# Another order of signs, units, turns and one load between the last two heads and the last stage

## The chip, the cores and the metric

One Trainium2 chip; the kernel runs on one of its cores. The metric is the time of one execution in microseconds (us), measured on the device. Engines are called TensorE (PE), VectorE (DVE), ScalarE (ACT), GpSimd (POOL) and SyncE (SP), as in the profile.

## What is computed

Two layers over a graph of 4096 nodes with 512 features, each of the form x = x + f(relu(layernorm(x)), adj). The first is a masked attention. The second, which the change touches, is a graph attention with 8 heads of width 64, followed by a small network:

```python
Wh = jnp.einsum('nf,hfd->hnd', x, W)
e_src = jnp.einsum('hnd,hd->hn', Wh, a1)
e_dst = jnp.einsum('hnd,hd->hn', Wh, a2)
e = jax.nn.leaky_relu(e_src[:, :, None] + e_dst[:, None, :], ALPHA)
e = jnp.where(adj[None] > 0, e, NEG)
att = jax.nn.softmax(e, axis=-1)
h = jax.nn.elu(jnp.einsum('hnm,hmd->hnd', att, Wh))
enc = jnp.transpose(h, (1, 0, 2)).reshape(x.shape[0], -1)
out = jax.nn.relu(enc @ W1.T + b1)
out = jax.nn.relu(out @ W2.T + b2)
out = jax.nn.relu(out @ W3.T + b3)
out = out @ W4.T + b4
```

## The kernel before

The graph attention (`graph_attention`) takes the nodes in 8 blocks of 512 (BLOCKS) and the heads in two groups of four (GROUPS, GROUP). Since the leaky relu has two slopes, each edge belongs to one of two sums by the sign of e_src + e_dst. For one head of one block there are 8 chunks (CHUNKS) of 4 tiles of 128 neighbours:

- ScalarE (`gates`, L1354) takes the sign for each tile of a chunk, four or three instructions; VectorE does the missing one (`compare`, L1383).
- VectorE makes two masks, the cells of the chunk: `below` (L1394, gate AND edges) and `above` (L1400, edges XOR lower).
- TensorE (`chunk`, L1512) multiplies both masks with the features, 16 pairs of matmuls, into four banks of PSUM. Even heads use banks 0 to 3, odd heads 4 to 7.
- VectorE (`combine`, steps 0 to 7, L1409 to L1435) reads the sums of head h between the cells of head h + 1, and after the last head `correct` ends the block; GpSimd stores it to `enc_dram`.

The masks lie in a ring of eight slots, one head's worth, so ScalarE may run up to one head ahead of VectorE, and VectorE one head ahead of TensorE.

The last stage (`mlp`) works on blocks of 512 nodes as well. It loads a block of enc and x1 (SP's queue), applies elu in four instructions, turns the block with 16 fp32 transposes (`turn`, L1649, four tiles of four), splits each turned tile into two fp16 halves (`high_turned` on ScalarE, L1713; `low_turned` on VectorE, L1759), and runs four layers (L1655, L1668) with relus on ScalarE (L1719, L1720) and the low halves on VectorE (L1765). The elu is `signs` on VectorE (neg = min(enc, 0), L1749), `exp_neg` on ScalarE (exp of neg, L1707, and relu of enc, L1708) and `elu` on VectorE (L1753). All blocks share one buffer neg. `turned`, `turn_high`, `turn_low`, `elu_done`, `neg_done` and `exp_done` are the semaphores between them.

`step(i)` of each engine holds layers 1 to 3 of block i, the turns of block i + 1, the elu of block i + 2 and layer 4 of block i - 1. In front of step(0) stands a seam written out by hand. Each engine executes its own list strictly in the order in which it is written. The last stage's constants, buffers for enc and weights lie where nothing of the last heads is read any more; block 0's enc has a place of its own in `words`, and block 1's lies over the features of head 0. The seam, in each engine's order:

- ScalarE: gates of heads 0 to 2 of the last block; exp_neg(0); gates of head 3; exp_neg(1); the high halves of block 0's four tiles; step(0).
- VectorE: cells of heads 0 to 2; signs(0); cells of head 3 (with head 2's sums between them); elu(0); signs(1); elu(1); the low halves of four tiles; the two reductions of head 3's sums (`last_steps(0, 2)`); step(0).
- TensorE: head 3's chunks 0 to 5; four turns of block 0; chunks 6 and 7; step(0).
- SP: block 0's enc (L1329); block 1's enc once head 0 is used (L1611); x1 of blocks 0 and 1 once head 3 is used (L1614); enc of block 2 after 4 turned tiles and of block 3 after 8 (L1611); then a loop.

In step(0), VectorE's `signs(2)` needs block 2's enc, and stands ahead of `low(0, 1)`, for which TensorE waits before its second layer.

Of the kernel before, what the change touches and what calls it, by code (L numbers as in the profile page):

```python
# [767 lines left out]
GROUP = 4  # L768
# [441 lines left out]
def graph_attention(nc, sems, block, made, d, psum, edge_dram, srow_dram, parts_dram, enc_dram, node, x_parts, words, mlp_in):  # L1210
# [8 lines left out]
    GROUPS = HEADS // GROUP  # L1219
# [4 lines left out]
    with nullcontext(made["stack"]) as ctx:  # L1224
# [120 lines left out]
        @block.scalar  # L1345
        def _(act):
            def gates(gr, b, h, p0, p1):
                for c in range(p0, p1):
                    n = head_number(gr, b, h) * CHUNKS + c
                    wait_alone(act, below_done, n + 1, sems.act)  # L1350
                    for a in range(CHUNK):
                        t = c * CHUNK + a
                        if BY_DVE.get(c) != a:
                            ins = nc.scalar.activation(gate[:, c % RING, a], s_row[:, h % 2], ACT.Sign, scale=1.0,  # L1354
                                                       bias=node["gate_d"][:, t:t + 1, gr * GROUP + h])
                    ins.then_inc(gate_done, 1)

            def heads(gr, b, h1, h0=0):
                for h in range(h0, h1):
                    act.wait_ge(s_in[h % 2], ((gr * BLOCKS + b) * (GROUP // 2) + h // 2) * 16 + 16)  # L1360
                    gates(gr, b, h, 0, CHUNKS)

            act.sem_inc(below_done, RING)
            act.wait_ge(*made["gates"])
            act.wait_ge(*made["features"])
            for gr in range(GROUPS):
                if gr == GROUPS - 1:
                    constants.weights_high(act, mlp_views(words)[0], mlp_in)
                with act.Fori(0, BLOCKS - 1 if gr == GROUPS - 1 else BLOCKS) as b:
                    heads(gr, b, GROUP)  # L1370
            heads(GROUPS - 1, BLOCKS - 1, GROUP - 1)
            made["last_gates"] = lambda: heads(GROUPS - 1, BLOCKS - 1, GROUP, GROUP - 1)


        @block.vector
        def _(dve):
# [108 lines left out]
            for gr in range(GROUPS):  # L1485
# [2 lines left out]
                    constants.weights_low(dve, mlp_views(words)[0])  # L1488
                with dve.Fori(1, BLOCKS - 1 if gr == GROUPS - 1 else BLOCKS) as b:
                    heads(gr, b, (gr, b - 1, GROUP - 1))  # L1490
            heads(GROUPS - 1, BLOCKS - 1, (GROUPS - 1, BLOCKS - 2, GROUP - 1), GROUP - 1)
            made["last_cells"] = lambda: heads(GROUPS - 1, BLOCKS - 1, None, GROUP, GROUP - 1)
            def last_steps(k0, k1):

                for k in range(k0, k1):
# [7 lines left out]
        @block.tensor  # L1503
        def _(pe):
            def chunk(gr, b, h, c):

                n = head_number(gr, b, h) * CHUNKS + c
                slot, t = c % RING, c * CHUNK
                FIRST_COLS, SECOND_COLS = slice(0, 3 * COLS), slice(3 * COLS, 5 * COLS)

                def add(s, cols, stationary, x, tile, start, stop):
                    return nc.tensor.matmul(psum[:, h % 2 * SUBS + s, cols], stationary, x[:, h, tile].rearrange("p q c -> p (q c)"),  # L1512
                                            start=start, stop=stop, skip_group_check=True)

                pe.wait_ge(cells_done, n + 1)
                for a in range(CHUNK):
                    for s in range(SUBS):
                        i = slice(s * P, (s + 1) * P)
                        add(s, FIRST_COLS, upper[:, slot, a, i], x1, t + a, c == 0 and a == 0, False)
                        last = add(s, SECOND_COLS, lower[:, slot, a, i], x2, t + a, False, c == CHUNKS - 1 and a == CHUNK - 1)  # L1520
                last.then_inc(cells_used, 1)

            pe.sem_inc(head_step, 14)
            for done, value in (*made["products"], *made["parts"], made["columns"]):
                pe.wait_ge(done, value)
            for gr in range(GROUPS):

                for b in range(BLOCKS):
                    for h in range(GROUP):
                        if gr:  # L1530
                            pe.wait_ge(parts_in[h], 32)
                        pe.wait_ge(head_step, 14 + (head_number(gr, b, h) - 2) * 7 + 2)
                        for c in range(CHUNKS):
                            if (gr, b, h) != (GROUPS - 1, BLOCKS - 1, GROUP - 1) or c < CHUNKS - 2:
                                chunk(gr, b, h, c)
            made["last_chunks"] = lambda c0, c1: [chunk(GROUPS - 1, BLOCKS - 1, GROUP - 1, c) for c in range(c0, c1)]

# [10 lines left out]
def mlp(nc, sems, block, made, d, psum, x1_dram, enc_dram, words, mlp_in, x_parts):  # L1548
# [6 lines left out]
    with ExitStack() as ctx:  # L1555
# [49 lines left out]
        @block.sync  # L1605
        def _(sp):
            enc_stored, stored_before, stored_each = made["enc_stored"]

            def load_enc(b, par):
                sp.wait_ge(enc_stored, stored_before + (b + 1) * stored_each)  # L1610
                sp.dma_start(enc[par], enc_v[b]).then_inc(enc_in[par], 16)  # L1611

            def load_x1(b, par):
                sp.dma_start(x1[:, par], x1_v[b]).then_inc(x_in[par], 16)  # L1614

            def store(b, par, n_stored):
                wait_alone(sp, out_done, 2 + (b + 1) * SUBS, sems.sp)
                sp.dma_start(out_v[b], x1[:, par]).then_inc(out_stored[par], 16)
                sp.wait_ge(out_stored[par], n_stored * 16)

            sp.wait_ge(*made["first_head_used"])
            load_enc(1, 1)
            sp.wait_ge(*made["last_head_used"])
            for par in range(2):
                load_x1(par, par)
            for b in range(2):

                sp.wait_ge(turned, b * 4 + 4)
                load_enc(b + 2, b)
            with sp.Fori(1, BLOCKS // 2 - 1) as it:  # L1630
                for par in range(2):
                    b = it * 2 + par
                    sp.wait_ge(turned, b * 4 + 4)
                    load_enc(b + 2, par)
                    store(b - 2, par, it)
                    load_x1(b, par)
            for b in range(BLOCKS - 2, BLOCKS + 2):
                store(b - 2, b % 2, b // 2)
                if b < BLOCKS:
                    load_x1(b, b % 2)  # L1640

        @block.tensor
        def _(pe):
# [51 lines left out]
            FIRST = 0  # L1695
            pe.wait_ge(weights_in, 80)
            pe.wait_ge(*made["third_head_summed"])
            turn(0, 0, range(4))
            made["last_chunks"](6, 8)
            pe.wait_ge(weight_low, 4)  # L1700
            all_steps(pe, step)

        @block.scalar
        def _(act):
            def exp_neg(b, par):
                act.wait_ge(neg_done, b + 1)
                nc.scalar.activation(neg[:], neg[:], ACT.Exp).then_inc(exp_done, 1)  # L1707
                nc.scalar.activation(enc[par], enc[par], ACT.Relu).then_inc(exp_done, 1)  # L1708

            def high_turned(b, par, tiles):  # L1710
                for t in tiles:
                    act.wait_ge(turned, b * 4 + t + 1)
                    nc.scalar.copy(enc_t[par][:, 0, t, :], psum[:, t % 2, :]).then_inc(turn_high, 1)  # L1713

            def relu(i, k):

                dst, tile, bank = relus[k]
                act.wait_ge(layer_done, i * 5 + k + 1)
                nc.scalar.activation(dst[:, 0, tile], psum[:, bank, :], ACT.Relu, scale=1.0 / UP, bias=biases[:, k:k + 1])  # L1719
                nc.scalar.activation(full[:, k], psum[:, bank, :], ACT.Relu, scale=1.0 / UP, bias=biases[:, k:k + 1]).then_inc(relu_done, 1)  # L1720

            def step(i, par, half_i):
                for k in range(2):
                    if exists(i):
                        relu(i, k)
                    if exists(i + 1):
                        high_turned(i + 1, 1 - par, (2 * k, 2 * k + 1))
                if exists(i + 2):
                    exp_neg(i + 2, par)
                if exists(i):  # L1730
                    for k in range(2, 5):
                        relu(i, k)

            exp_neg(0, 0)
            made["last_gates"]()
            exp_neg(1, 1)
            act.wait_ge(constants_in, 32)
            act.wait_ge(*made["second_head_used"])
            high_turned(0, 0, range(4))
            all_steps(act, step)  # L1740

        @block.vector
        def _(dve):
# [53 lines left out]
            dve.sem_inc(out_done, 2)  # L1797
            dve.sem_inc(turn_low, 2)
            signs(0, 0, 1)
            made["last_cells"]()  # L1800
            elu(0, 0)
            signs(1, 1, 1)
            elu(1, 1)
            dve.wait_ge(*made["second_head_used"])
            low_turned(0, 0, range(4))
            made["last_steps"](0, 2)
            all_steps(dve, step)

# [86 lines left out]
```

## Time and profile before

| | |
|---|---|
| time, median of 3 runs | 3223.95 us (3220.3 to 3225.12) |
| the profiled execution | 3223.02 us |
| its span, first to last instruction | 3221.0 us |
| mean granted clock of TensorE | 0.970 |
| TensorE busy | 3051.8 us, 95% |
| VectorE busy | 2454.1 us, 76% |
| ScalarE busy | 2074.6 us, 64% |
| GpSimd busy | 267.3 us, 8% |
| L1512, both matmuls of the chunks | 1167.6 and 1167.2 us busy, 8192 each |

The profile is that of one execution. All times in rows are microseconds from the first instruction, durations ns where marked. The busy share is an average over stages that have different limits, so what a change in one place is worth is read from the instructions around that place. An instruction's idle time and its releaser stand in brackets behind it. The granted clock is given as a share of 2.4 GHz: 1.00 is 2.4 GHz and 0.50 is 1.2 GHz. Matmuls overlap, so the distance between starts is what a matmul costs.

### The profile page before, as it was taken

What the parts mean: (1) busy time and instruction counts of PE and PEld (TensorE: products, weight loads), DVE (VectorE), ACT (ScalarE), POOL (GpSimd) and SP (SyncE); (2) the same over time, 40 slices, a digit from 0 to 9 for tenths busy, and PEclk for the clock granted to TensorE, in tenths of its full rate; (3) what the DMA queues carried; (4) which work ended last, traced back from release to release, by engine and by line L of the source; (5) the groups of instructions that cost most, each with busy time, mean ns of one, the idle gap of its engine ahead of it and who ended that gap; (6) DMA issues with size and microseconds to landing.
All of it is one profiled execution on the core that took longest, in us unless ns stands there. A gap on an engine that the chain in (4) does not pass through costs nothing. (4 is left out here: it accounts for less than half of the span.)

```text
span 3221.0 us, 89256 instructions
## 1 busy us (share of the span) xinstructions
PE 3051.8 (95%) x29188; PEld 2391.1 (74%) x29188; DVE 2454.1 (76%) x4448; ACT 2074.6 (64%) x3270; POOL 267.3 (8%) x350
## 2 busy tenths in 40 slices
PE   7998599999999999999995989999999999999989
PEld 4445466666666666666643779999999999999944
DVE  3665788888888888888833788888888888888765
ACT  1454444544454444444414589999999999999665
POOL 0221000000000000000005340000000000000000
PEclk8999799999999999999997999999999999999989
DMA  4444313333333333333304241112115111112134
GB/s 146 154 155 111 68 62 77 79 81 81 78 85 85 85 85 85 85 85 85 72 16 127 69 127 51 54 54 64 47 51 186 51 48 47 53 55 62 46 139 155
DMA packets 205715, 269.01 MB, mean 84 GB/s; under 512 B 12192, under 2 KB 152736, under 8 KB 203232
## 3 DMA queue, kind: packets, MB, share of 16 engines
q1 hardware_dynamic: 195808, 224.37, 21.6%
q0 software_dynamic: 9728, 41.95, 7.4%
q8 instruction: 148, 2.42, 0.3%
q14 instruction: 31, 0.25, 0.0%
HBM read 271.20 MB, written 62.19 MB: 104 GB/s over the span
## 5 line engine op out<-in xcount | busy, mean ns | idle before, releaser
L1512 PE MATMUL psum<-x_parts,upper 128*128 128x195 bf16 x8192 | 1167.6, 248 | 14.5 <-DVE upper L1400 14.5
L1512 PE MATMUL psum<-x_parts,lower 128*128 128x130 f16 x8192 | 1167.2, 221 | 0.0
L1354 ACT ACTIVATE gate<-s_row,gate_d 128x512 int8<-128x512 f32 x1792 | 1100.0, 709 | 45.3 <-DMA s_row<-srow_dram 33.4
L1512 PEld LDWEIGHTS psum<-x_parts,upper 128*128 128x128 fp8e4 x8192 | 798.3, 97 | 16.3 <-issue 12.7
L1512 PEld LDWEIGHTS psum<-x_parts,lower 128*128 128x128 fp8e4 x8192 | 800.8, 98 | 0.1
L489 PE MATMUL psum<-h_t,g 128*128 128x256 f16 x6144 | 680.0, 274 | 47.9 <-DVE strip L551 34.9
L489 PEld LDWEIGHTS psum<-h_t,g 128*128 x6144 | 604.0, 98 | 124.5 <-issue 48.7
L504 PE MATMUL psum<-v,prob 128*128 (+1 forms) x1024 | 389.3, 380 | 0.0
L506 PE MATMUL psum<-v,prob 128*128 (+1 forms) x1024 | 389.2, 380 | 0.0
L505 PE MATMUL psum<-v,prob 128*128 (+1 forms) x1024 | 389.2, 380 | 0.0
L682 ACT ACTIVATE weight<-strip 128x512 f32 x256 | 161.3, 630 | 345.3 <-DVE strip L551 344.5
L1394 DVE TENSOR_TENSOR lower<-gate,edges 128x512 int32<-128x512 int32 x512 | 354.9, 693 | 34.2 <-ACT gate L1354 18.4
L1400 DVE TENSOR_TENSOR upper<-edges,lower 128x512 int32<-128x512 int32 x512 | 350.5, 685 | 0.0
L551 DVE SCALAR_TENSOR_TENSOR strip<-psum,c_all,adj 128x256 f32 (+1 forms) x512 | 223.4, 478 | 76.2 <-PE psum L489 53.7
L695 ACT ACTIVATE prob<-strip x256 | 161.0, 629 | 185.5 <-DVE strip L606 88.6
L610 DVE TENSOR_TENSOR prob<-weight,prob 128x512 f32 (+1 forms) x256 | 177.1, 692 | 128.0 <-ACT weight L698 128.0
L698 ACT ACTIVATE weight<-strip 128x512 f32 x256 | 160.7, 628 | 156.8 <-DVE mass L621 144.8
L606 DVE TENSOR_TENSOR strip<-strip,least 128x512 f32 (+1 forms) x256 | 173.8, 684 | 28.6 <-POOL least L713 28.6
L506 PEld LDWEIGHTS psum<-v,prob 128*128 (+1 forms) x1024 | 100.3, 98 | 121.7 <-issue 1.3
L504 PEld LDWEIGHTS psum<-v,prob 128*128 (+1 forms) x1024 | 101.8, 99 | 119.7 <-issue 1.1
L685 ACT ACTIVATE mark<-weight,bound 128x512 bf16<-128x512 f32 x256 | 184.9, 722 | 8.3
L505 PEld LDWEIGHTS psum<-v,prob 128*128 (+1 forms) x1024 | 100.3, 98 | 119.5 <-issue 1.1
(183 smaller groups left out, 2896.2 us busy)
## 6 DMA issues: line engine op xcount, KB each, us to landing
adj<-adjT SPq DMA_DIRECT2D x256, 256.0 KB, 2.6
edges<-edge_dram SPq DMA_DIRECT2D x64, 512.0 KB, 3.9
edge_dram<-adjT POOLq DMA_DIRECT2D x32, 512.0 KB, 11.5
s_row<-srow_dram SPq DMA_DIRECT2D x64, 256.0 KB, 3.4
key_t<-keyT SPq DMA_DIRECT2D x8, 1024.0 KB, 5.5
x_tile<-x SPq DMA_DIRECT2D x32, 256.0 KB, 3.1
value_t<-valueT SPq DMA_DIRECT2D x8, 1024.0 KB, 5.3
ht_dram<-h_stage SPq DMA_DIRECT2D x16, 512.0 KB, 2.9
```

The costliest lines, as they stand in the source:

```text
L489: last = nc.tensor.matmul(psum[:, bank, a * QB:(a + 1) * QB], key[kh], h_t[:, hh, t, :], start=first, stop=(t == T - 1 and kh == 1))
L504: nc.tensor.matmul(out, high, v[:, 0, jt, :], start=start, stop=False)
L505: nc.tensor.matmul(out, high, v[:, 1, jt, :], start=False, stop=False)
L506: last = nc.tensor.matmul(out, low, v[:, 0, jt, :], start=False, stop=stop)
L551: ins = nc.vector.scalar_tensor_tensor(out=strip[:, k * 2 + a, :], in0=psum[:, bank, a * QB:(a + 1) * QB], scalar=c_all[:, bass.ds(k * 2 + ...
L606: nc.vector.tensor_tensor(t, t, least[:, 1:2, :].broadcast_to([P, 2, QB]), ALU.add).then_inc(shifted, 1)
L610: nc.vector.tensor_tensor(prob[:, 1, bass.ds(k * 2, 2), :], weight[:], prob[:, 0, bass.ds(k * 2, 2), :], ALU.subtract).then_inc(low_done, 1)
L685: nc.scalar.activation(mark[:], weight[:], ACT.Relu, scale=-MARK, bias=bound[:, 0:1]).then_inc(mark_done, 1)
L1354: ins = nc.scalar.activation(gate[:, c % RING, a], s_row[:, h % 2], ACT.Sign, scale=1.0, bias=node["gate_d"][:, t:t + 1, gr * GROUP + h])
L1394: nc.vector.tensor_tensor(words_of(lower[:, slot]), words_of(gate[:, slot]), words_of(edges[:, t:t + CHUNK, :]), ALU.bitwise_and).then_inc ...
L1400: nc.vector.tensor_tensor(words_of(upper[:, slot]), words_of(edges[:, t:t + CHUNK, :]), words_of(lower[:, slot]), ALU.bitwise_xor).then_in ...
L1512: return nc.tensor.matmul(psum[:, h % 2 * SUBS + s, cols], stationary, x[:, h, tile].rearrange("p q c -> p (q c)"), start=start, stop=stop ...
```

## The change

It moves parts of the seam, and adds and removes no instruction:

- VectorE does signs(0) ahead of head 2's cells instead of behind them, and elu(0) and signs(1) between the cells of heads 2 and 3; elu(1) comes between the low halves of tiles 0, 1 and of tiles 2, 3.
- ScalarE does exp_neg(0) ahead of head 2's gates, and then the gates of both heads.
- TensorE turns tiles 0 and 1 after five chunks of the last head, tiles 2 and 3 after two more, and then does the last chunk.
- SP issues block 2's enc ahead of the x1 loads, as soon as 4 tiles are turned; block 3's stays behind them.

```diff
@@ ScalarE, graph_attention
-            heads(GROUPS - 1, BLOCKS - 1, GROUP - 1)
-            made["last_gates"] = lambda: heads(GROUPS - 1, BLOCKS - 1, GROUP, GROUP - 1)
+            heads(GROUPS - 1, BLOCKS - 1, GROUP - 2)
+            made["last_gates"] = lambda h: heads(GROUPS - 1, BLOCKS - 1, h + 1, h)
@@ VectorE, graph_attention
-            heads(GROUPS - 1, BLOCKS - 1, (GROUPS - 1, BLOCKS - 2, GROUP - 1), GROUP - 1)
-            made["last_cells"] = lambda: heads(GROUPS - 1, BLOCKS - 1, None, GROUP, GROUP - 1)
+            heads(GROUPS - 1, BLOCKS - 1, (GROUPS - 1, BLOCKS - 2, GROUP - 1), GROUP - 2)
+            made["last_cells"] = lambda h: heads(GROUPS - 1, BLOCKS - 1, None, h + 1, h)
@@ TensorE, graph_attention
-                            if (gr, b, h) != (GROUPS - 1, BLOCKS - 1, GROUP - 1) or c < CHUNKS - 2:
+                            if (gr, b, h) != (GROUPS - 1, BLOCKS - 1, GROUP - 1) or c < CHUNKS - 3:
@@ SP, mlp
             sp.wait_ge(*made["first_head_used"])
             load_enc(1, 1)
+            sp.wait_ge(turned, 4)
+            load_enc(2, 0)
             sp.wait_ge(*made["last_head_used"])
             for par in range(2):
                 load_x1(par, par)
-            for b in range(2):
-
-                sp.wait_ge(turned, b * 4 + 4)
-                load_enc(b + 2, b)
+            sp.wait_ge(turned, 8)
+            load_enc(3, 1)
@@ TensorE, mlp
-            turn(0, 0, range(4))
-            made["last_chunks"](6, 8)
+            turn(0, 0, (0, 1))
+            made["last_chunks"](5, 7)
+            turn(0, 0, (2, 3))
+            made["last_chunks"](7, 8)
@@ ScalarE, mlp
             exp_neg(0, 0)
-            made["last_gates"]()
+            made["last_gates"](2)
+            made["last_gates"](3)
             exp_neg(1, 1)
@@ VectorE, mlp
             signs(0, 0, 1)
-            made["last_cells"]()
+            made["last_cells"](2)
             elu(0, 0)
             signs(1, 1, 1)
+            made["last_cells"](3)
+            dve.wait_ge(*made["second_head_used"])
+            low_turned(0, 0, (0, 1))
             elu(1, 1)
-            dve.wait_ge(*made["second_head_used"])
-            low_turned(0, 0, range(4))
+            low_turned(0, 0, (2, 3))
             made["last_steps"](0, 2)
```

## Rows read from the trace of the kernel before

**Rows 1.** Busy time by window: start:end, us, engines, granted clock, DMA share, GB/s.
```profile
3004.00:3022.20 18.20, 18.20 (x260) 18.20 (x258) 14.64 (x28) 11.93 (x20) 0.00 (x0) 1.00 0.39 132
...
3107.00:3122.57 15.57, 15.57 (x82) 8.06 (x80) 11.46 (x16) 11.13 (x17) 0.00 (x0) 1.00 0.48 179
```

**Rows 2.** TensorE in order of time: start, us, line, operation, [idle before <-releaser].
```profile
3041.98 0.24 PE L1512 MATMUL psum<-x_parts,upper 128*128 128x195 bf16 x1 [1.74 <-DVE upper L1400]
...
3059.50 1.06 PE L1649 MATMUL psum<-words 128*128 128x128 f32 x8 [2.23 <-DVE words L1753]
...
3067.20 1.97 PE L1649 MATMUL psum<-words 128*128 128x128 f32 x8 [6.63 <-DVE x_parts L1759]
...
3074.81 0.60 PE L1655 MATMUL psum<-x_parts,w_half 128*128 128x512 f16 x2
...
3088.11 2.72 PE L1655 MATMUL psum<-x_parts,w_half 128*128 128x512 f16 x6 [6.21 <-DVE x_parts L1765]
3093.03 1.46 PE L1655 MATMUL psum<-x_parts,w_half 128*128 128x512 f16 x3 [2.21 <-DVE x_parts L1765]
```

**Rows 3.** Who waited for whom, 2980 to 3080: total us, times, longest.
```profile
PE psum L1512 <- DVE upper L1400: 2.8, 3, 1.7
```

**Rows 4.** ScalarE in order of time.
```profile
2991.33 24.60 ACT L1354 ACTIVATE gate<-s_row,gate_d 128x512 int8<-128x512 f32 x40
3032.52 1.91 ACT L1707 ACTIVATE neg<-neg 128x2048 f32<-128x2048 f32 x1 [16.58 <-DVE neg L1749]
...
3036.13 17.24 ACT L1354 ACTIVATE gate<-s_row,gate_d 128x512 int8<-128x512 f32 x28
3060.51 1.91 ACT L1707 ACTIVATE neg<-neg 128x2048 f32<-128x2048 f32 x1 [7.14 <-DVE neg L1749]
...
3082.22 1.07 ACT L1713 CAST x_parts<-psum 128x512 f16<-128x512 f32 x2
3087.39 1.91 ACT L1707 ACTIVATE neg<-neg 128x2048 f32<-128x2048 f32 x1 [4.11 <-DVE neg L1749]
```

**Rows 5.** VectorE in order of time.
```profile
3013.08 0.68 DVE L1394 TENSOR_TENSOR lower<-gate,edges 128x512 int32<-128x512 int32 x1
...
3014.91 0.68 DVE L1400 TENSOR_TENSOR upper<-edges,lower 128x512 int32<-128x512 int32 x1
...
3022.21 0.97 DVE L1409 TENSOR_REDUCE num<-psum 128x260 f32<-128x780 f32 x1 [2.98 <-PE psum L1512]
...
3031.26 1.22 DVE L1749 TENSOR_SCALAR neg<-words 128x2048 f32<-128x2048 f32 x1
...
3056.93 2.28 DVE L1753 SCALAR_TENSOR_TENSOR words<-neg,words 128x2048 f32<-128x2048 f32 x1
...
3079.51 1.28 DVE L1759 TENSOR_TENSOR x_parts<-psum,x_parts 128x512 f16<-128x512 f32 x2
3086.13 1.23 DVE L1749 TENSOR_SCALAR neg<-words 128x2048 f32<-128x2048 f32 x1 [5.35 <-DMA words<-enc_dram]
...
3104.07 1.21 DVE L1749 TENSOR_SCALAR neg<-x_parts 128x2048 f32<-128x2048 f32 x1
```

**Rows 6.** SP's issues in order of time.
```profile
3011.22 0.68 SPq L1329 DMA_DIRECT2D words<-enc_dram  x1
...
3075.00 0.92 SPq L1614 DMA_DIRECT2D x_parts<-x_dram  x2
3076.02 0.45 SPq L1611 DMA_DIRECT2D words<-enc_dram  x1
```

**Rows 7.** DMA issues, 3010 to 3022 (KB each, us to landing); then `words`, 2990 to 3130.
```profile
words<-enc_dram SPq DMA_DIRECT2D x1, 1024.0 KB, 6.3
...
DMA to landing us min/median/max: 5.3/6.3/10.0
```

**Rows 8.** Busy time by window, columns as in rows 1.
```profile
3061.50:3071.50 10.00, 4.30 (x27) 4.10 (x28) 4.87 (x5) 4.85 (x6) 0.00 (x0) 0.50 0.01 2
3085.50:3098.50 13.00, 8.18 (x19) 2.70 (x20) 7.96 (x10) 7.39 (x8) 0.00 (x0) 0.50 0.16 61
```

## The prediction

> **What bounds the kernel now.** I read first the stretches by window, to know what the engines are worth when nothing disturbs them: in one head of the graph attention TensorE is busy for all of 18.20 us, 8 chunks of 2.28, at the full granted clock, and one block of the last stage takes 15.57 us, again with TensorE busy throughout [rows 1]. Nothing in those two loops is touched, so only the seam between them can change. There I read TensorE's instructions in order of time and look for brackets, the idle time in front of an instruction: 1.74 before the last head, 2.23 before the first transposes, 6.63 before the next ones, 6.21 and 2.21 inside the first step of the last stage [rows 2]. The waits of the seam add two short holes inside the last head: chunks waited for cells 2.8 us in three waits, of which 1.74 is the one before the head, so 1.0 lies inside [rows 3]. Then ScalarE and VectorE in order of time [rows 4, 5], to see why: the last head's gates start on ScalarE only at 3036.13, because the exp of block 0 stands in front of them in program order, and that exp waited 16.58 us for `signs(0,0)`, which VectorE reaches only after all of head 2's cells. Everything up to 3074.81, where step(0) begins, follows from that. The 6.21 us later on have another cause: `signs(2)` ran at 3086.13 straight after the load of block 2 landed [rows 5], and that load was issued at 3076.02, behind two x1 loads that wait for the last head [rows 6].
>
> **The change, part by part.** No instruction is added or dropped; six things change place. I walk the seam again in the new order, with durations of rows, and compare two times: the start of step(0) on TensorE (T0, 3074.81 before) and the start of its third layer (3093.03 before) [rows 2]. From there on the same chain of VectorE and TensorE follows, so what is gained there is gained at the end.
>
> *(a) signs(0,0) goes ahead of head 2's cells, exp(0) ahead of head 2's gates.* VectorE is done with head 1's cells where head 2's begin, 3013.08 [rows 5]. It then waits for block 0's data: issued 3011.22 [rows 6] and landed 6.3 us later, so 3017.5 [rows 7]. That wait is new. Behind it in VectorE's queue stand all of head 2's cells; behind the exp in ScalarE's queue stand all of head 2's gates, which today run ahead and are finished by 3015.9 [rows 4]. In the old trace gates start 4.87 us after signs(0,0) starts (3036.13 - 3031.26) [rows 4, 5]; so head 2's gates start at 3022.4, and everything that follows is a copy of how the old trace starts head 3 with empty hands, 13.7 us earlier: TensorE's first matmul of head 2 at 3041.98 - 13.7 = 3028.3, ScalarE's last gate at 3036.13 + 17.24 - 13.7 = 3039.7, VectorE's last cell at 3056.93 - 13.7 = 3043.2. TensorE finishes head 1 at 3022.2 (VectorE's reduction of head 1's sums starts then) [rows 5]. So a **new idle stretch of 6.1 us** opens between heads 1 and 2, where there is none today. Head 2 then takes 18.2 plus the two holes of 1.0, with the tails of the matmuls in front of them a little more: it ends near 3048.
>
> *(b) elu(0,0) and signs(1,1) between the two heads' cells.* 2.28 and 1.22 us [rows 5]: head 3's cells start at 3043.2 + 3.5 = 3046.7. Its gates need nothing of that: they start at 3039.7 and end 17.24 later, at 3056.9. With gates ready VectorE gives the first cell after 2.51 us (3014.91 + 0.68 - 3013.08 in the old head 2) [rows 5], so head 3 starts on TensorE at 3049.4, 1.2 after head 2 ended (1.74 today). Later cells come in time: the old head 2 took 18.2 us for all, 3 of them waiting for the sums.
>
> *(c) Two turns after 5 chunks, two after 7.* The turns of tiles 0 and 1 need only elu(0), done at 3045.5. TensorE runs 5 chunks to 3060.8, 8 transposes (0.9 at full clock) [rows 2] to 3061.7, 2 chunks to 3066.3, 8 transposes to 3067.2, one chunk to **3069.4**. In its shadow: exp(1) starts at 3056.9 when the gates are done and takes 3.6, so ScalarE copies the first two tiles at 3061.7 to 3062.8, VectorE subtracts them until 3063.5 and does elu(1) until 3065.8, before tile 2 is turned; tiles 2 and 3 are copied and subtracted by 3068.8, before T0. The 2.23 and 6.63 us of idle thus go. T0 comes **5.4 us earlier**. A check by idle time: 6.1 + 1.0 + 1.2 = 8.3 now, against 1.74 + 1.0 + 2.23 + 6.63 = 11.6, and the old seam also ran the eight transposes in 1.97 instead of 1.06 [rows 2] and the first half of the chunks behind them at half clock [rows 8], some 2 us more.
>
> *(d) Block 2 is loaded at `turned` 4, ahead of the x1 loads.* Its issue falls at about 3067.3. The old trace has such loads at 5.3, 6.3 and 10.0 us, the last being the one behind 2 MB of x1 [rows 7]. I take 6.3, landed 3073.6; by the ends 3072.6 and 3077.3. VectorE wants it at T0 + 6.0 = 3075.4, where the subtraction of block 1's first two tiles ends (today at 3079.51 + 1.28 = 3080.8 [rows 5]). So the stall is gone. What is late next is ScalarE: its copies of block 1's tiles 2 and 3 end at 3083.29 [rows 4], in the new frame 3077.9, and only then exp(2) can start, 4.1 us earlier in relation to T0 than today's 3087.39 [rows 4]. exp(2), the third relu and the subtraction behind it take 5.64 us to the third layer (3093.03 - 3087.39), so it starts at 3083.5 instead of 3093.03: of the 5.35 us that VectorE stood still **4.1 are gained**. Were the load to take 10.0 us, exp(2) would start at 3078.6: 0.7 lost.
>
> The Trainium skill, "DMA: Bandwidth & Descriptors", Queues, rings and completion order, says that descriptors in one ring are started in order, so by it the x1 loads, issued 2 us later on the same queue, cannot push block 2 back and the 0.7 is not lost. The trace has no such pair to show it.
>
> *(e) x1 loads at the head's end, block 3 after 8 turns.* x1 and block 3 are first read in step(1). signs(3) ran at 3104.07 [rows 5], in the new frame 3094.6, and the eighth turn falls near T0 + 7.1 = 3076.5, so block 3 has 18 us and x1, issued at 3069.5, more, against 10.0 for the slowest load [rows 7]: nothing.
>
> *(f) Clock.* Today the granted clock is at 0.50 from about 3061.5 to 3071.5 and from 3085.5 to 3098.5, both times after TensorE had stood nearly idle for some us [rows 8]; full work brought it back some 4.3 us after 3067.20 and 10.4 us after 3088.11. The new gap of 6.1 us is as long as those two, so I expect it to fall there, and head 2 to start at 1.2 GHz. Half of 4.3 to 10.4 us is 2.2 to 5.2 us lost. Head 2 has 1.0 us of holes and 1.2 us of idle behind it to lose them in. I take 2.2, since the work behind is dense as after 3067.20: net nothing; at the other end 3.0. In step(0) the 2.21 us wait stays and grows to about 4.3, so the clock probably still falls and costs what it costs today; if it does not, three matmuls in front of the relu that VectorE waits for take 0.65 instead of 1.3, and 0.7 more is gained.
>
> The Trainium skill, "TensorE: Matmul & The Clock Gate", HAM oscillation, speaks against the change here: a gap of TensorE throttles the array, and half of the throttled time is lost each time. By it, and with the old stretches' 10 and 13 us, all of it as work, the new gap would cost 5.0 to 6.5 us, less the 2.2 of slack, and the time be 3217.2 to 3218.7. On the half the trace agrees (eight transposes 1.97 against 1.06); it also shows TensorE busy for only 4.3 of the 10 and 8.2 of the 13 us.
>
> **Sum.** 5.4 + 4.1 = 9.5 us. The profiled execution took 3223.02 (span 3221.0), which gives 3213.5; the median is 0.9 higher, so I predict 3214.4. Its own range is 3212.5 to 3216.
>
> **Rivals.**
> *Half the gain.* The load of block 0 is now on the path from its first microsecond: if it landed after 10.0 instead of 6.3 us [rows 7], all of (a) to (c) would shift by 3.7, gain 5.8, 3218.1. Against it: its issue, and what is in front of it, are not changed. Or the clock in head 2 costs its 3.0: gain 6.5, 3217.4. For it: the longer of the two recoveries had holes in its work, and head 2 has two.
> *The transfer is late anyway.* If signs(2) still waits as long in relation to T0 (block 2 sharing the DMA engines with x1 from 3069.4), (d) gives nothing: gain 5.4, 3218.5. Against it: a load with no x1 in front of it took 5.3 or 6.3 us, and this one has 2 us start and 8.1 us until it is wanted.
> *Slower.* One mechanism: the clock does not come back in heads 2 and 3, as their chunks are fed with holes. At half clock a chunk is 4.56 us; head 2 and the five chunks of head 3 ahead of the turns lose 13 x 2.28 = 29.6, less 2.2, so net 17.9 slower: 3241.8. It decides from the point where 18 us are lost, about eight chunks at half clock. Against it: the same pattern of holes, in the old last head, starting after 1.74 us of idle, left the clock at full, and all dense work brought it back.
> *The order does not bind.* If head 2's gates did not wait for block 0's data (the exp run late anyway), the gap of 6.1 would vanish and the gain be larger; program order on ScalarE speaks plainly against it.
>
> **Numbers.** Forecast 0.66; half the gain, by either cause, 0.18; transfer late 0.07; slower 0.05; the rest, 0.04, a larger gain. A measurement of this kernel tells some 0.2%, 6.4 us, from no change, so the line is at 3217.5. Faster: the forecast, the larger gain and the part of the half gains that falls under the line, 0.77. Within 0.2%: the rest of the half gains and the late transfer, 0.18. Slower: 0.05. The range that leaves 2 in 10 out begins at 3211 (clock kept, 0.7; both loads at 5.3, 1.0; and 1.7 for the runs' own spread) and ends at 3219.5, past the late transfer.
>
> **What would show it.** signs(0,0) at about 3017.6 straight behind its load, and a bracket of 6 us before head 2's first matmul; the clock at 0.50 for some us there; the last head's first matmul near 3049.4; the third bracket of the old seam (6.63) gone and step(0) at 3069 to 3070; signs(2) waiting for no load; the third layer 9.5 us earlier than 3093.03, with exp(2) right behind ScalarE's copies. Wrong would be: a gap before head 2 of 10 us or more, a clock that stays low past 3040, or a wait for a DMA in step(0).

## The result and the profile after

The changed kernel took 3210.36 us (median of 6 runs, 3205.94 to 3213.75), the kernel before 3222.12 in the runs beside it (6 runs, 3216.37 to 3227.78). The ratio is 0.9961, with a 95% interval of 0.9947 to 0.9976. It is faster, as was forecast, and the time lies 0.6 us below the range of 3211.0 to 3219.5.

The profiled execution of the changed kernel has a span of 3204.4 us. Its TensorE in order of time, around the seam (start, us, line, operation, idle before and its releaser), to be laid beside [rows 2]:

```profile
1884.90 0.32 PE L1512 MATMUL psum<-x_parts,upper 128*128 128x195 bf16 x1 [10.56 <-DVE upper L1400]
...
3021.40 0.32 PE L1512 MATMUL psum<-x_parts,upper 128*128 128x195 bf16 x1 [5.67 <-DVE upper L1400]
...
3062.42 0.38 PE L1655 MATMUL psum<-x_parts,w_half 128*128 128x512 f16 x1
...
3070.81 1.02 PE L1655 MATMUL psum<-x_parts,w_half 128*128 128x512 f16 x4 [1.30 <-DVE x_parts L1768]
...
3076.45 0.61 PE L1655 MATMUL psum<-x_parts,w_half 128*128 128x512 f16 x1 [4.18 <-DVE x_parts L1768]
...
3087.02 0.55 PE L1649 MATMUL psum<-words 128*128 128x128 f32 x3 [0.44 <-DVE x_parts L1762]
```

The brackets of 1.74, 2.23 and 6.63 are gone, and one of 5.67, new, stands ahead of head 2. Step(0) begins at 3062.42. The 6.21 in front of the second layer has become 1.30 and the 2.21 in front of the third 4.18. The first line is the first chunk matmul of the whole stage: in the old kernel's profile it stands at 1891.35. So 6.45 of the 16.6 us between the two spans lie ahead of everything that was edited. That is why I read the seam from here on as a distance from this matmul.

VectorE and ScalarE of the same execution, in two fences, against [rows 5] and [rows 4]:

```profile
3010.68 1.23 DVE L1752 TENSOR_SCALAR neg<-words 128x2048 f32<-128x2048 f32 x1 [3.84 <-DMA words<-enc_dram]
3018.13 0.69 DVE L1394 TENSOR_TENSOR lower<-gate,edges 128x512 int32<-128x512 int32 x1 [6.22 <-ACT gate L1354]
...
3068.32 1.22 DVE L1752 TENSOR_SCALAR neg<-words 128x2048 f32<-128x2048 f32 x1
```

```profile
3011.94 1.91 ACT L1709 ACTIVATE neg<-neg 128x2048 f32<-128x2048 f32 x1 [19.34 <-DVE neg L1752]
3013.75 1.89 ACT L1710 ACTIVATE words<-words 128x2048 f32<-128x2048 f32 x1
3015.55 34.39 ACT L1354 ACTIVATE gate<-s_row,gate_d 128x512 int8<-128x512 f32 x56
3049.85 1.89 ACT L1709 ACTIVATE neg<-neg 128x2048 f32<-128x2048 f32 x1
...
3069.83 1.07 ACT L1715 CAST x_parts<-psum 128x512 f16<-128x512 f32 x2
3070.77 1.94 ACT L1709 ACTIVATE neg<-neg 128x2048 f32<-128x2048 f32 x1
```

signs(0) waits for its load (3.84), ScalarE for signs(0) (19.34), and then the 56 gates of two heads run without a hole: the chain that step (a) names, with its numbers. signs(2) has no bracket: it no longer waits. exp(2) starts at the moment ScalarE's copies end, as step (d) says.

SP's issues of the same execution, against [rows 6]:

```profile
3004.89 0.56 SPq L1329 DMA_DIRECT2D words<-enc_dram  x1
3005.55 0.45 SPq L1611 DMA_DIRECT2D x_parts<-enc_dram  x1
3060.34 0.37 SPq L1611 DMA_DIRECT2D words<-enc_dram  x1
3062.61 0.92 SPq L1614 DMA_DIRECT2D x_parts<-x_dram  x2
```

Block 0's load took 5.8 us (3004.89 to 3010.68). Block 2's is issued 2.3 us ahead of x1, and no longer behind it.

### The profile page after: what moved, and what is told of

Read it like the earlier page. It is cut to its first block and busy times, and to the rows that moved or that the text cites. A ratio compares the mean times of both kernels' runs of the same rounds, so it can differ in the third digit from the quotient of the medians.

```text
span 3204.4 us, 89249 instructions
## 1 busy us (share of the span) xinstructions
PE 3043.8 (95%) x29180; PEld 2391.4 (75%) x29188; DVE 2454.3 (77%) x4448; ACT 2074.8 (65%) x3270; POOL 267.7 (8%) x350
```

## The experiments

Three numbers are read from each profile: T0, from the first chunk matmul to the start of step(0); then from there to the third layer; then the rest, in which I set apart the way to the second transposes of block 2, where step(1) waits for VectorE. The last column is what is left from there to the end of the span.

| kernel | T0 | to third layer | to block 2's second turns | to the end | sum |
|---|---|---|---|---|---|
| before | 1183.46 | 18.22 | 10.58 | 117.39 | 1329.65 |
| before_again | 1182.67 | 18.34 | 9.81 | 117.46 | 1328.28 |
| before_third | 1182.76 | 18.32 | 9.81 | 117.41 | 1328.30 |
| after | 1177.52 | 14.03 | 10.57 | 117.38 | 1319.50 |
| after_again | 1178.23 | 14.03 | 10.57 | 115.75 | 1318.58 |
| after_third | 1178.66 | 14.02 | 10.57 | 117.40 | 1320.65 |
| after_fourth | 1178.22 | 14.03 | 10.58 | 117.25 | 1320.08 |
| load_alone | 1183.22 | 14.02 | 10.58 | 117.46 | 1325.28 |
| load_undone | 1178.04 | 18.35 | 10.57 | 117.41 | 1324.37 |
| turns_undone | 1179.48 | 14.03 | 10.30 | 115.78 | 1319.59 |
| signs_undone | 1179.23 | 14.02 | 10.16 | 115.72 | 1319.13 |
| signs_undone_again | 1179.26 | 14.03 | 10.10 | 115.76 | 1319.15 |
| signs_mid | 1170.41 | 14.03 | 9.81 | 117.39 | 1311.64 |
| signs_mid_relu | 1170.46 | 11.93 | 10.35 | 117.02 | 1309.76 |

### Both kernels again

No edit.

> The changed kernel once more, unchanged. Theory A (the prediction's gain was right but for 0.7 us, and the rest of the difference between the predicted and the measured median is scatter of the stages ahead of the change): from the first chunk matmul (L1512) to the end of the span it takes 1319.5 us again, within 1, while the time at which that first matmul starts moves by several us from run to run (1884.9 here, 1891.4 in the profile before). Rival B (the change also makes the work ahead of the seam shorter): the first chunk matmul starts near 1885 each time the changed kernel runs and near 1891 each time the old one does, and the ratio stays at or below 0.9961 by more than the seam explains (0.9968).

> The kernel before once more, as a kernel of its own. Theory A: ratio 1.000 within its interval, 1329.6 us from the first chunk matmul to the end within 1, and a first matmul that may start anywhere between 1884 and 1892. Rival B: it starts near 1891 again.

Measured: the changed kernel 3210.86 us (6 runs), ratio 0.9964 (0.9952 to 0.9977); the old one 3219.51 (11 runs) against 3221.34 (28 runs), ratio 0.9999 (0.9990 to 1.0008). The first chunk matmul of the changed kernel stood at 1890.22 this time, that of the old kernel at 1888.62. Rival B, which ties an early start to the changed kernel, is out by the trace; its other half, a ratio better than the seam explains, was left open by the interval and is taken up at the end. The old kernel's stretch (1328.28 for 1329.6) missed its "within 1" by 0.3.

### The load alone, and all but the load

```diff
 # load_alone, against before; load_undone is the reverse, against the changed kernel
             sp.wait_ge(*made["first_head_used"])
             load_enc(1, 1)
+            sp.wait_ge(turned, 4)
+            load_enc(2, 0)
             sp.wait_ge(*made["last_head_used"])
             for par in range(2):
                 load_x1(par, par)
...
+            sp.wait_ge(turned, 8)
+            load_enc(3, 1)
```

> The kernel before with only the loads of SP in the new order (block 2 at the fourth turned tile, ahead of the x1 loads). By the prediction's step (d) alone: signs(2) waits for no load, exp(2) follows the copies of tiles 2 and 3, and the third layer starts 4.1 us earlier in relation to step(0): 1325.5 from the first chunk matmul to the end, ratio 0.9987. Rival (the transfer is late anyway, since it then runs beside 2 MB of x1): signs(2) still waits and the stretch stays within 1 us of 1329.6.

> The changed kernel with SP's loads in the old order. By the prediction: step(0) starts as in the changed kernel, block 2 is issued behind x1 and lands some 10 us later, signs(2) waits for it and exp(2) starts 4.2 us later: 1323.7 from the first chunk matmul to the end. Rival (the load's place gave nothing, all of the gain is in the order of the engines): 1319.5.

Measured: load_alone 3215.38 us (10 runs), ratio 0.9989 (0.9979 to 0.9998), and 14.02 instead of 18.29 us (mean of three) to the third layer: 4.3 gained where 4.1 was forecast. load_undone 3214.92 us (10 runs), ratio 0.9977 (0.9968 to 0.9986), 18.35 instead of 14.03. Its VectorE shows the old wait back:

```profile
3079.32 1.23 DVE L1752 TENSOR_SCALAR neg<-words 128x2048 f32<-128x2048 f32 x1 [5.47 <-DMA words<-enc_dram]
```

Its issues of 3067 to 3080, with the time to landing at the end of the row:

```profile
x_parts<-x_dram SPq DMA_DIRECT2D x2, 1024.0 KB, 6.9
words<-enc_dram SPq DMA_DIRECT2D x1, 1024.0 KB, 10.1
```

and those of the changed kernel, 3060 to 3071:

```profile
x_parts<-x_dram SPq DMA_DIRECT2D x2, 1024.0 KB, 8.4
words<-enc_dram SPq DMA_DIRECT2D x1, 1024.0 KB, 5.5
```

The same megabyte lands in 5.5 us when it goes first and in 10.1 us when it goes last; x1 takes 1.5 us more, and in the changed kernel no instruction waits for x1. The transfer is not late anyway, so that rival of the prediction is out.

### The turns undone

```diff
-                            if (gr, b, h) != (GROUPS - 1, BLOCKS - 1, GROUP - 1) or c < CHUNKS - 3:
+                            if (gr, b, h) != (GROUPS - 1, BLOCKS - 1, GROUP - 1) or c < CHUNKS - 2:
...
-            turn(0, 0, (0, 1))
-            made["last_chunks"](5, 7)
-            turn(0, 0, (2, 3))
-            made["last_chunks"](7, 8)
+            turn(0, 0, range(4))
+            made["last_chunks"](6, 8)
...
-            low_turned(0, 0, (0, 1))
             elu(1, 1)
-            low_turned(0, 0, (2, 3))
+            low_turned(0, 0, range(4))
```

> The changed kernel with the turns as before: six chunks of the last head, four turned tiles, two chunks, and elu(1) ahead of all four low halves. Theory (the turns' new place is worth what TensorE would stand while elu(1) and the low halves of two tiles are made): tiles 2 and 3 are turned some 1.4 us after TensorE is done with tile 1, so step(0) starts 1.4 us later and the stretch from the first chunk matmul to the end is 1320.4 against 1319.0 (mean of the two profiles of the changed kernel). Rival (most of the removed 6.63 us hangs on this part): 4 us or more later, 1323 or above.

Measured: 3214.48 us (8 runs), ratio 0.9979 (0.9969 to 0.9990); the stretch is 1319.59. T0 is 1.3 us later than the changed kernel's 1178.16 (mean of four), where 1.4 was expected, and TensorE shows the short wait in the middle of the turns:

```profile
3063.65 0.55 PE L1649 MATMUL psum<-words 128*128 128x128 f32 x3 [1.12 <-DVE x_parts L1760]
```

In this profile the 1.3 us come back later (10.30 and 115.78 in the table), by the clock, as shown below. The rival, 4 us at T0, is out for this execution. The times say more than the trace: these 8 runs have a mean of 3214.5 us, 3.8 above that of the changed kernel's 25 runs (3210.6), with a 95% interval of some 2 us to either side, and the profiled execution (3211.05) is the fastest of the eight. 1.3 of the 3.8 us are located, at T0. Where the rest would lie, and whether it is more than scatter, stays open.

### The early signs undone

```diff
-            exp_neg(0, 0)
             made["last_gates"](2)
+            exp_neg(0, 0)
             made["last_gates"](3)
...
-            signs(0, 0, 1)
             made["last_cells"](2)
+            signs(0, 0, 1)
+            made["last_cells"](3)
             elu(0, 0)
             signs(1, 1, 1)
-            made["last_cells"](3)
```

> The changed kernel with signs(0), exp(0), elu(0) and signs(1) at their old places, so that only turns and load are new. Walked by the same rows: no idle time ahead of head 2, the old 1.74 ahead of head 3, some 4.6 us before the first turns (elu(0) ends after all cells) and one short wait for the low half of tile 0; step(0) starts 0.9 us later than in the changed kernel. 1319.9 from the first chunk matmul to the end. So the early signs would give nearly nothing, as they buy with 6 us ahead of head 2 what they save behind it. Rival (the early signs bring most of the seam's 5.8 us): 1324 or more.

> The kernel with only turns and load in new places (signs(0), exp(0), elu(0), signs(1) where the old kernel has them) once more, beside the changed kernel on one chip. Theory: it and the changed kernel are the same within 1 us from the first chunk matmul to the end (1319.1 and 1319.0 so far), since the early signs buy with 6 us ahead of head 2 what they save behind it. Rival (its median of 3208.64 was not scatter, it is some 2 us better than the changed kernel): 1317.5 or less.

Measured: 3208.64 us (4 runs), ratio 0.9955 (0.9939 to 0.9970), and the second time 3210.53 us (8 runs), ratio 0.9972 (0.9961 to 0.9982). T0 is 1.1 us later than in the changed kernel (0.9 expected), the stretch 1319.13 and 1319.15 against 1319.70 (mean of four), both with the shorter end of 115.7 to 115.8 us. That is 0.8 below the 1319.9 expected at first, and the second profile is within the 1 us; the second rival, 1317.5 or less, is out. TensorE stands where it was expected to:

```profile
3056.98 1.94 PE L1649 MATMUL psum<-words 128*128 128x128 f32 x8 [4.48 <-DVE words L1756]
```

So turns and signs each bring about three quarters of T0's further gain of 5.1 us without the other. With the load in place and neither, T0 is 1183.22; with the turns alone 1179.25; with the signs alone 1179.48; with both 1178.16. They largely fill the same hole, and the second of them adds 1.1 to 1.3 us at T0. At the end nothing can be measured of the early signs: the 12 runs without them have a mean of 3210.5 us, the 25 with them 3210.6. Of the turns' new place that can't be said, as shown above.

### signs(0) in the middle of head 2

```diff
 # ScalarE: exp_neg(0) after four chunks of head 2's gates; VectorE: signs(0) after four chunks of its cells
+                gates(GROUPS - 1, BLOCKS - 1, h, 0, CHUNKS // 2)
+                between()
+                gates(GROUPS - 1, BLOCKS - 1, h, CHUNKS // 2, CHUNKS)
...
+                    if c == CHUNKS // 2 and between is not None:
+                        between()
...
-            exp_neg(0, 0)
-            made["last_gates"](2)
+            made["last_gates_split"](2, lambda: exp_neg(0, 0))
...
-            signs(0, 0, 1)
-            made["last_cells"](2)
+            made["last_cells_split"](2, lambda: signs(0, 0, 1))
```

> The changed kernel with signs(0) and exp(0) in the middle of head 2: after VectorE's fourth chunk, where it waits for TensorE anyway, and after ScalarE's fourth chunk of gates. Block 0's data has landed by then, and TensorE still has the end of head 1 and four chunks of cells. Theory: the idle time ahead of head 2 (5.7 to 6.4 us) goes, and with it the half clock behind it (2.6 us lost), less what the cells of the later chunks are short: step(0) starts 8.3 us earlier, 1310.7 from the first chunk matmul to the end, ratio to before 0.9943. Rival (the cells of head 2's second half come late, since ScalarE's gates stand behind the exp): holes of 3 us or more inside head 2, 1314 or above.

Measured: 3200.72 us (5 runs), ratio 0.9936 (0.9923 to 0.9950), the stretch 1311.64. T0 is 7.75 us earlier than in the changed kernel, where 8.3 was expected. TensorE has a single hole left between the last block's head 1 and step(0):

```profile
3036.12 0.24 PE L1523 MATMUL psum<-x_parts,upper 128*128 128x195 bf16 x1 [1.24 <-DVE upper L1408]
```

and VectorE takes signs(0) without a bracket, since the load landed long before; its own wait, now for the second half of the gates, costs TensorE nothing:

```profile
3012.89 1.22 DVE L1762 TENSOR_SCALAR neg<-words 128x2048 f32<-128x2048 f32 x1
3020.34 0.69 DVE L1402 TENSOR_TENSOR lower<-gate,edges 128x512 int32<-128x512 int32 x1 [6.22 <-ACT gate L1354]
```

This version beats both kernels. It also prices the new gap: the changed kernel has 6.4 us of it (mean of four) and 2.8 us lost behind it, this version 1.24 us before head 3, and T0 differs by 7.75 us.

### The third relu ahead of exp(2)

```diff
 # step(0) only, on top of signs_mid
+                if i is FIRST:
+                    relu(i, 2)
                 if exists(i + 2):
                     exp_neg(i + 2, par)
                 if exists(i):
-                    for k in range(2, 5):
+                    for k in range(3 if i is FIRST else 2, 5):
                         relu(i, k)
...
                 if exists(i):
                     low(i, 2)
+                if i is FIRST:
+                    made["last_steps"](2, 10)
                 if exists(i + 2):
                     elu(i + 2, par)
...
-                if i is FIRST:
-                    made["last_steps"](2, 10)
```

> signs_mid, and in step(0) ScalarE does the third relu ahead of exp(2), VectorE the eight last steps of the last head (L1416 to L1448) behind the third low half instead of at the end of the step. Theory: the third layer no longer waits for the exp (3.6 us) but for VectorE and ScalarE in turn, it starts 2.0 us earlier, and step(1) is not held by the eight small instructions: 2.2 us less than signs_mid, 1308.5. Rival (elu(2), now later, holds the turns of block 2 in step(1)): no gain or a loss against signs_mid.

Measured: 3200.67 us (5 runs), ratio 0.9928 (0.9914 to 0.9941), the stretch 1309.76, 1.9 less than signs_mid, where 2.2 less (1308.5 as a whole) was forecast. The third layer starts 2.10 us earlier (2.0 expected), and the rival's wait is there too, though short:

```profile
3074.43 0.39 PE L1666 MATMUL psum<-x_parts,w_half 128*128 128x512 f16 x1 [2.08 <-DVE x_parts L1782]
...
3081.26 1.09 PE L1660 MATMUL psum<-words 128*128 128x128 f32 x8 [1.09 <-DVE words L1770]
```

By the medians it cannot be told from signs_mid; by the trace it is 1.9 us ahead, 0.4 of them in the last column, which scatters by more than that.

### Both kernels for their traces

No edit.

> The changed kernel a third time. So far its seam gives 9.9 us (1329.65 and 1328.28 against 1319.50 and 1318.58 us from the first chunk matmul to the end), its medians 11.8 and 10.5 us. Theory A (the rest is scatter of the stages ahead): 1319.0 within 1 again, and the ratio over these runs on either side of 0.9969, the seam's value, within its interval. Rival B (about 1.5 us more are gained somewhere ahead of the seam): a third median 11 us or more below the old kernel's, with an interval that ends below 0.9969.

> The kernel before a third time, for its trace. From the first chunk matmul to the end: 1329.65 and 1328.28 us so far. Theory A (the seam gives what was predicted, 9.4 us by three profiles of the changed kernel, and what the medians show beyond it is scatter): 1329.0 within 1.2, and a median within 2 us of 3221.5. Rival C (the two profiles of the old kernel happened to catch short seams, and its usual stretch is some 2 us longer): 1330.5 or more.

> The changed kernel a fourth time, for its trace: 1319.50, 1318.58 and 1320.65 us from the first chunk matmul to the end so far. The idle time ahead of head 2 was 5.67, 6.40 and 6.92 us. Theory A: 1319.6 within 1.2, longer where that idle time is longer, and a ratio whose interval holds 0.9971, which is 9.4 us. Rival B (some 2 us are gained outside the seam): an interval below 0.9971.

Measured: after_third 3209.07 us (5 runs), ratio 0.9964 (0.9950 to 0.9977); before_third 3221.19 (11 runs), ratio 1.0000 (0.9991 to 1.0009); after_fourth 3211.72 (8 runs), ratio 0.9971 (0.9961 to 0.9982). The first chunk matmul of after_fourth stood 8 us later than that of the first profile of the same kernel:

```profile
1892.92 0.32 PE L1512 MATMUL psum<-x_parts,upper 128*128 128x195 bf16 x1 [10.56 <-DVE upper L1400]
```

after_third's stretch (1320.65) missed the 1319.0 within 1, and its median came 12.7 us below the old kernel's, one of the two signs that rival B asked for; the other, an interval that ends below 0.9969, did not come. after_fourth kept both of its bounds. Rival C is out (1328.30). Rival B has no support in the traces: over all 14 profiles the first chunk matmul starts between 1884.90 and 1892.92, in the three of the old kernel at 1891.35, 1888.62 and 1888.00 (mean 1889.3), in the four of the changed one at 1884.90, 1890.22, 1888.95 and 1892.92 (mean 1889.2). The changed kernel's 25 runs have a mean of 3210.6, the 99 of the old kernel 3220.9, each scattering by 3 us; the difference is 10.2, with a 95% interval of 1.4 to either side. The seam gives 9.0, inside it.

## Why the prediction missed, step by step

**Term by term**, means of three profiles of the old kernel and of four of the changed one:

| | forecast | measured |
|---|---|---|
| T0 earlier | 5.4 | 1182.96 - 1178.16 = 4.8 |
| step(0) shorter, to the third layer | 4.1 | 18.29 - 14.03 = 4.3 |
| step(1), to block 2's second turns | 0 | 10.07 - 10.57 = -0.5 |
| from there to the end | 0 | 117.42 - 116.95 = 0.5 |
| sum | 9.5 | 9.0 |

**The step that failed is the last one of the sum**, "the median is 0.9 higher, so I predict 3214.4", and with it the 1.7 us for the runs' own spread in the range. The walk gives a difference; I hung it on the median of the three runs shown, 3223.95. The old kernel's median over 99 runs is 3221.2, 2.8 lower. 3221.2 - 9.0 is 3212.2 and with the forecast's 9.5 it is 3211.7; the measured 3210.36 is 1.3 to 1.8 below these, which the scatter of a median of 6 runs covers (its standard deviation is some 1.5 us), and the other three medians of the changed kernel are 3210.86, 3209.07 and 3211.72. The range's lower end had 1.7 us for "the runs' own spread", set below the best case. The spread was visible in the three runs (4.8 us between the lowest and the highest), and the end of a range for a median over other runs has to carry the error of the base as well.

**(a), the new gap: right in its mechanism, its size in a scatter that I had as one number.** Forecast 6.1 us; measured 5.67, 6.40, 6.92 and 6.43 in the four profiles. It follows the load of block 0, from issue to signs(0) 5.8, 6.5, 7.0 and 6.5 us, where I took 6.3; head 2's first matmul starts 10.7 us behind signs(0) in all four, where the forecast has 10.8. The rival in which the order does not bind is out. The price of 7.75 us that signs_mid shows for gap and clock together is not a term of the sum, since the old order had holes of its own.

**(b) and (c): the mechanism right, the size 0.6 too large, and blind to what the parts are worth.** 0.5 of the 0.6 is the choice of profile: against the one that was walked (1183.46) T0 comes 5.3 earlier. The recorded sum has a slip too: 3046.7 + 2.51 is 3049.2 and not 3049.4, which would have made the gain 5.6. The walk never asked what one part gives without the other. Each gives about three quarters (1179.25 and 1179.48 against 1183.22). The early signs, the larger part of the edit, could have been left out.

**(d), the load: right**, in the wait that goes, in what is late next (exp(2) behind the copies), and in its size (4.3 against 4.1). The Trainium skill, "DMA: Bandwidth & Descriptors", Queues, rings and completion order, has descriptors of one ring start in order. The run agrees with it: block 2 landed in 5.5 us with 2 MB of x1 issued 2.3 us behind it on the same queue.

**(f), the clock: right for head 2, and the term that I left at zero in step(1) has both signs.** In the changed kernel the granted clock fell to 1.2 GHz in the new gap and TensorE worked at it from 3021.40 on (columns as in rows 1):

```profile
3021.40:3026.00 4.60, 4.60 (x34) 4.43 (x35) 2.98 (x5) 4.60 (x9) 0.00 (x0) 0.50 0.00 2
```

13 chunks then took 32.4 us, from 3021.40 to the first transposes at 3053.84, instead of 13 x 2.28 = 29.6, and head 3 was not idle for a moment: the 2.8 us went where the holes were expected, as forecast ("net nothing"). In after_third the half clock ended sooner, after 3.4 us of work, and a hole before head 3 took its place:

```profile
3026.59:3030.03 3.44, 3.44 (x26) 3.25 (x27) 2.28 (x4) 3.44 (x7) 0.00 (x0) 0.50 0.01 2
3047.66 0.24 PE L1512 MATMUL psum<-x_parts,upper 128*128 128x195 bf16 x1 [1.08 <-DVE upper L1400]
```

1.7 us of clock and 1.1 of hole are again 2.8, and from head 2's first matmul to step(0) it takes 41.02 us in all four profiles. So the length of the half clock did not move T0 in these four; T0 moved with the gap alone. The slow outcome, in which the clock stays low through two heads, did not come in any of the four. In step(1) the clock decides 0.77 us. before_again has it back at the third layer, and the changed kernel has it low:

```profile
3089.63:3094.63 5.00, 5.00 (x28) 2.78 (x29) 4.49 (x5) 3.32 (x6) 0.00 (x0) 1.00 0.01 3
```

```profile
3076.45:3081.45 5.00, 5.00 (x12) 1.80 (x13) 3.76 (x4) 2.53 (x4) 0.00 (x0) 0.50 0.00 2
```

To block 2's second turns the first takes 9.81, the second 10.57. Two of the three old profiles had the quick one, none of the four changed ones: the forecast had 0.7 as something that might be gained, and it was lost in the mean, 0.5.

The Trainium skill, "TensorE: Matmul & The Clock Gate", HAM oscillation, charges half of every throttled stretch. The 2.8 us lost behind the new gap are less than the estimate of 5.0 to 6.5 that I had worked out by it from the old stretches' full length: the measurement decides, and here the half is right only of the part in which TensorE works.

## What to carry to other kernels

Forecast a difference from the trace, and then treat the base as a measurement with an error of its own: here a median of three runs was off by 2.8 us, more than a quarter of the gain. When several moves aim at one seam, walk each with the others left out; here two of three largely filled the same hole. An operation that needs a fresh load belongs where its engine waits anyway: moved from ahead of head 2 into its middle, it brought T0 another 7.75 us forward.

## What the runs showed beyond that

*The stages ahead scatter by 8 us.* The first chunk matmul starts between 1884.90 and 1892.92. The old kernel and the changed one, identical up to there, stood within 0.3 us of each other at SP's first issue of the stage between (1701.26 and 1701.01) and 6.5 us apart at its end. Two windows of 20 us at its beginning, of the old kernel and of the changed one:

```profile
1718.00:1738.00 20.00, 17.86 (x157) 10.69 (x158) 7.36 (x18) 11.97 (x19) 13.93 (x11) 0.69 0.42 120
```

```profile
1718.00:1738.00 20.00, 16.99 (x202) 11.18 (x201) 9.91 (x24) 14.40 (x24) 14.53 (x12) 0.87 0.48 147
```

The granted clock is 0.69 against 0.87 and 202 matmuls are done instead of 157. It is not the change: the changed kernel's three other profiles have 0.68, 0.71 and 0.66 in this window, the old kernel's 0.72 and 0.73, and in these seven profiles the first chunk matmul comes the later, the lower the clock is there. That the clock is the cause and not a companion of late loads was not tried.

*The end has two levels 1.65 us apart.* From block 2's second turns to the end it takes 117.4 or 115.75 us, but for two profiles that lie a little below the upper level (117.25 and 117.02). Nearly the last 20 us of the span, of after and of after_again:

```profile
3184.00:3204.00 20.00, 12.29 (x48) 4.92 (x47) 6.13 (x9) 3.69 (x6) 0.00 (x0) 0.85 0.28 105
```

```profile
3188.60:3208.60 20.00, 12.12 (x55) 5.17 (x54) 6.83 (x10) 3.69 (x6) 0.00 (x0) 1.00 0.30 114
```

In the longer one the granted clock falls for a while behind the last block's short waits, in the shorter one it stays at full. That the clock makes the two levels was read from these rows and not tried by an experiment.
